# A Householder loop with an unscaled next row, a front part two graphs deeper, side work divided anew, and sign counting in pieces

## The chip, the cores and the metric

The kernel runs as one program on the 8 cores of a Trainium2 chip. Each core has five engines that run side by side: PE (matrix products, results into PSUM), DVE (vector), ACT (scalar functions), POOL (general, without access to PSUM) and SP (which here issues the transfers). The cores share nothing in this kernel: each takes 16 of the 128 graphs, and each solves the same 120x120 eigenproblem for itself. The metric is the time on the device in microseconds (us) of the slowest core.

## The reference

x is (128, 120, 512), adj is a (120, 120) adjacency. What matters here:

```python
degv = A.sum(axis=0) + A.sum(axis=1) - jnp.diagonal(A)
Ln = dinv[:, None] * (jnp.diag(degv) - A) * dinv[None, :]     # dinv = degv ** -0.5
_, U = jnp.linalg.eigh(Ln)
agg = jnp.einsum('vn,bvd->bnd', U, relu(layernorm(x)))
h = jax.nn.relu(agg @ W1 + b1)
...                                     # a non-local block, then U turned back, then a second layer
```

The eigenvectors U stand at the head: no graph can go past the first product before they are there. Only the layer norm, relu and the product with W1, which need no U, can be done ahead (U acts on the nodes, W1 on the channels).

## The kernel before, in words

A core works in four stages, one block of instructions per engine each. (1) A short stage makes the Laplacian. (2) The Householder stage turns it into a tridiagonal matrix in `STEPS` = 118 steps. (3) The search stage finds the 120 eigenvalues by counting signs of pivots in three rounds (`ROUNDS` = 2, and a first one on a grid), and solves for the vectors. (4) The graph stage takes the 16 graphs in quads through both layers.

**One Householder step** (loop over j, lines 222 to 392). The current row x of the matrix is kept on all 120 partitions (`rowx`, two buffers), the matrix in `mat`, the product of the reflections in `qt`. DVE takes the norm (L337, accumulated into s2), the column form of the row (L339), sign and mask (L341, L345); ACT the square root (L281); DVE 1/norm (L350), nbeta (L356, the first element is x1 + nbeta), the vector as a column `v_column` (L361), ab (L363), off (L365) and the reciprocals of both in one instruction (L367). PE has meanwhile made y = matrix times the row (L254, it waits for `hh_xcol` of POOL L225 and for the matrix). Then DVE takes vy = v.y (L371), and the products of columns cs, half, vyh and nt (L374 to L379). ACT scales y by 1/off (`y_scaled`, L289) and the row by 1/ab (`vn_row`, L290). DVE makes nh (L383), the next row as x*nt - y_scaled (L388) and u_row (L391), in this order. PE adds the two outer products of u_row and vn_row to the matrix in PSUM (L270, L271), ACT copies it back (L295). Beside it `qt` is turned: PE L263, ACT L299, POOL L217. PE also runs products on zeros (`warm_products`, L61) which nobody reads: 20 ahead of the loop, 2 and 3 in each step.

Every engine does its instructions in the order of the code; a wait of one instruction holds all behind it. Instructions of one engine that need each other's result also wait on a semaphore, as `dve.wait_ge(hh["off"], n)` ahead of L367.

**The search stage** (lines 440 to 840). In each of the three rounds DVE runs a recurrence over 60 rows of a table of pivots (L666, L671; 16 or 24 shifts wide), after POOL has filled the rows from `HEAD` = 8 on (L475). Then DVE writes the signs of the whole table (L683), PE counts them (L513) and pairs the two halves (L516), and DVE goes on with L690. Beside the rounds stand, in a fixed order on PE, ACT and POOL, five pieces of weight preparation and the front part of the graphs: `SIDE_OF` says which stand ahead of which count on PE. One graph of the front part: ACT sum and square (L1042, L1044), POOL four small products and a power (L1051 to L1059), ACT relu into `front_h` (L1064), PE transposes into `front_t` (L1088), ACT copies them to `front_ht` (L1075), PE multiplies by W1 (L1097), ACT stores (L1082). There is one buffer of each. The first instructions of DVE in the stage are the batch-norm constants (`prep_dve`, L1294 to L1299).

## Time and profile before

| | us |
|---|---|
| median of 3 runs | 874.58 (874.57 to 875.45) |
| the profiled execution | 874.57 |
| its span, core 7, the slowest | 871.7 |
| spans of the 8 cores | 865.2 to 871.7 |
| Householder loop on core 7, from 33.5 | to 360.1 |
| search stage on core 7, from 362.4 | to about 530 |

The profiled execution took 874.57 us, of which 2.9 lie around the span of its slowest core. A profile's times count from the first instruction of a core. In a timeline a row is: start, duration, engine, line, what was done, output<-inputs, shape, and in brackets how long the engine had been idle and what ended that.

### The profile page before, as it was taken

The page shows a single profiled execution, that of the slowest core. Times are in us where ns is not written, and L with a number is a line of the kernel's source. Part 1 is how long each engine was busy: PE and PEld are TensorE (multiplying, and loading weights), DVE is VectorE, ACT ScalarE, POOL GpSimd, SP SyncE. Part 2 cuts the span into 40 slices and gives each one's busy share as a digit, 9 for nine tenths or more (in the row PEclk, how much of TensorE's full clock was granted, in tenths as well). Part 3 has the DMA queues.
Part 4 walks back from the last instruction along what each step waited for, and adds up shares of the span by engine and source line. Part 5 has one row for each costly group of instructions (what it writes and reads, how often), then busy time and mean ns, then how long its engine had stood idle before and what let it go on. Part 6 is the DMA issues. An engine that isn't in the chain of part 4 may idle for free. (4 is left out here: it accounts for less than half of the span.)

```text
span 871.7 us, 15329 instructions; the slowest of 8 cores (865.2 to 871.7 us)
## 1 busy us (share of the span) xinstructions
PE 735.8 (84%) x3862; PEld 524.2 (60%) x3862; DVE 653.7 (75%) x4398; ACT 337.5 (39%) x1065; POOL 207.9 (24%) x712
## 2 busy tenths in 40 slices
PE   0599999999999999566668617879999999999797
PEld 0476666666777777446454513547766776676485
DVE  1479999999999999894899985765467367546515
ACT  0234444444444444337173501334334334333321
POOL 0145555555444444313131100000000000000000
...
DMA packets 11218, 18.04 MB, mean 21 GB/s; under 512 B 2441, under 2 KB 3075, under 8 KB 11131
## 3 DMA queue, kind: packets, MB, share of 16 engines
...
## 5 line engine op out<-in xcount | busy, mean ns | idle before, releaser
L61 PE MATMUL hh_warm<-idle 128*128 128x256 bf16 x610 | 112.8, 287 | 21.2 <-DVE junk L310 21.2
L61 PEld LDWEIGHTS hh_warm<-idle 128*128 128x128 bf16 x610 | 52.4, 102 | 39.4 <-DVE junk L310 21.4
L671 DVE SCALAR_TENSOR_TENSOR pivot_table<-q_inv,fold_noff,pivot_table 120x12 f32<-120x12 f32 (+1 forms) x354 | 68.8, 236 | 0.0
L289 ACT ACTIVATE y_scaled<-hh_y,off_and_ab_inv 120x119 f32<-120x119 f32 (+58 forms) x118 | 36.8, 312 | 74.4 <-DVE junk_y L371 74.4
L1407 POOL TENSOR_TENSOR rs<-ve,half_power 120x1 f32<-120x1 f32 x16 | 8.8, 548 | 226.3 <-DVE ve L1747 226.3
L270 PE MATMUL hh_matrix<-u_row,vn_row 1*120 1x120 f32 x236 | 56.7, 321 | 7.0 <-DVE u_row L391 3.7
L666 DVE RECIPROCAL q_inv<-pivot_table 120x12 f32<-120x12 f32 (+1 forms) x354 | 59.6, 210 | 0.1
L281 ACT ACTIVATE hh_c_norm<-hh_c_s,half_power 120x1 f32<-120x1 f32 x118 | 34.8, 295 | 61.4 <-DVE junk L337 61.4
L270 PEld LDWEIGHTS hh_matrix<-u_row,vn_row 1*120 1x120 f32 x236 | 34.4, 183 | 38.1 <-DVE u_row L391 38.1
L254 PE MATMUL hh_y<-mat_a,hh_c_xcol 120*120 120x120 f32 x236 | 56.1, 321 | 1.2 <-POOL hh_c_xcol L225 1.2
L217 POOL TENSOR_TENSOR qt<-qt,q_add 120x120 f32<-120x120 f32 x118 | 53.0, 449 | 15.9 <-ACT q_add L299 9.3
L1097 PE MATMUL front_y<-w,front_ht 128*120 128x128 f32 x128 | 31.1, 420 | 19.5 <-ACT front_ht L1075 19.5
L254 PEld LDWEIGHTS hh_y<-mat_a,hh_c_xcol 120*120 120x120 f32 x236 | 35.1, 188 | 19.0 <-ACT mat_a L295 10.3
L266 PE MATMUL hh_matrix<-mat_a,ident 120*120 120x120 f32 x236 | 45.7, 276 | 0.0
L271 PE MATMUL hh_matrix<-vn_row,u_row 1*120 1x120 f32 x236 | 45.1, 271 | 0.0
L295 ACT ACTIVATE mat_a<-hh_matrix 120x118 f32<-120x118 f32 (+58 forms) x118 | 26.0, 220 | 42.2 <-PE hh_matrix L271 42.2
L299 ACT ACTIVATE q_add<-hh_r,hh_c_vcn 120x120 f32<-120x120 f32 x118 | 42.0, 356 | 0.2
L1097 PEld LDWEIGHTS front_y<-w,front_ht 128*120 128x120 f32 x128 | 26.4, 300 | 24.7 <-ACT front_ht L1075 24.7
L1611 ACT ACTIVATE prob<-bank,nmax 128x256 f32<-128x256 f32 x64 | 29.5, 473 | 27.5 <-DVE nmax L1719 27.5
L223 POOL TENSOR_TENSOR hh_c_alpha<-row_even,nudges 120x1 f32<-120x1 f32 x59 | 21.9, 371 | 64.4 <-DVE row_even L388 35.8
L1643 ACT ACTIVATE z_t<-bank 128x480 f32<-128x480 f32 x32 | 18.0, 576 | 48.7 <-PE bank L1527 24.1
L266 PEld LDWEIGHTS hh_matrix<-mat_a,ident 120*120 120x120 f32 x236 | 35.6, 192 | 0.0
...
## 6 DMA issues: line engine op xcount, KB each, us to landing
...
```

Of the source, the lines that this page charges most:

```text
L61: nc.tensor.matmul(bank[:, 0:WARM_COLUMNS], idle[:, 0:P], idle[:, 0:WARM_COLUMNS], start=True, stop=True)
L217: G.tensor_tensor(qt[:, :], qt[:, :], q_add[:, :], ALU.subtract).then_inc(hh["qt"], 1)
L254: nc.tensor.matmul(ps_y[0:N, 0:N], c["xcol"][:, 0:1].to_broadcast([N, N]), mat[:, 0:N], start=True, stop=True).then_inc(hh["y"], 1)
L266: nc.tensor.matmul(ps_m[0:N, 0:N], ident[0:N, 0:N], mat[:, 0:N], start=True, stop=False)
L270: nc.tensor.matmul(ps_m[0:N, 0:N], vn_row[:, :], u_row[:, 0:N], start=False, stop=False)
L271: nc.tensor.matmul(ps_m[0:N, 0:N], u_row[:, :], vn_row[:, 0:N], start=False, stop=True).then_inc(hh["upd"], 1)
L281: A(c["norm"][:, :], c["s2"][:, :], ACT.Sqrt, bias=keep.half_power[0:N, 4:5]).then_inc(hh["norm"], 1)
L289: A(ys[:, rest], ps_y[0:N, rest], ACT.Copy, scale=pair_inv[:, 0:1]).then_inc(hh["ys"], 1)
L299: A(q_add[:, :], ps_r[0:N, 0:N], ACT.Copy, scale=c["vcn"][:, 0:1]).then_inc(hh["qm"], 1)
L666: V.reciprocal(qinv[g][:, 0:per], table[:, i - 1, part[g]]).then_inc(s_inv[g], 1)
L671: V.scalar_tensor_tensor(table[:, i, part[g]], qinv[g][:, 0:per], fold_e2[:, i - 1:i], table[:, i, part[g]], ALU.mult, ALU.add).then_inc(s ...
L1097: last = nc.tensor.matmul(front.yb[0:N, 0:HID], htf[:, c, :], w1[:, c, :], start=(c == 0), stop=(c == DC - 1))
```

## The change

**In the Householder step.** y is now the product with the row divided by its norm: POOL makes `xunit` = xcol * 1/norm (a new instruction, it waits for 1/norm of DVE), and PE waits for it. The next row is x*gain - y, straight from PSUM, with gain = vy/ab: ACT's `y_scaled` is gone, and the row carries a factor that is taken out of diagonal and off-diagonal after the loop (`unscale`). ACT makes vn_row as soon as 1/ab is there. On DVE, turn and s2m become one instruction, ab and off become one, only ab is inverted, cs and half go, and `shares` (norm/2ab and nbeta/2ab, one instruction on two elements) comes between the reciprocal and vy. The next row is issued ahead of nh. PE makes the copy of the matrix ahead of the product for qt. There are 3 zero products in place of 2 in the first 32 steps, and 8 more ahead of the loop.

**In the search stage.** The batch-norm constants go from the head of the stage to the ends of rounds 0 and 1, POOL's share of them behind its table of round 1. POOL fills the table in two pieces. The signs are written in pieces of one PE product each (2 in round 0, 3 in the others), and PE counts each as it comes. The front part has two buffers of `front_h`, `front_t` and `front_ht`, its statistics run three graphs ahead in place of two, and PE transposes graph g+1 ahead of the product of graph g. Graphs are divided 5, 6, 5 over the three rounds in place of 6, 6, 4.

```diff
-SIDE_OF = [[("weight", 0)] + [("graph", g) for g in range(0, 6)],
-           [("weight", 1)] + [("graph", g) for g in range(6, 12)],
-           [("weight", 2), ("weight", 3), ("weight", 4)] + [("graph", g) for g in range(12, B)]]
-SCALED_BY = [7, 13, B]
+SIDE_OF = [[("weight", 0)] + [("graph", g) for g in range(0, 5)],
+           [("weight", 1)] + [("graph", g) for g in range(5, 11)],
+           [("weight", 2), ("weight", 3), ("weight", 4)] + [("graph", g) for g in range(11, B)]]
+LEAD = 3
+SCALED_BY = [4 + LEAD, 10 + LEAD, B]
+ROWS_BY = [24, HALF_N]
...
+WARM_MIDDLE, WARM_LATE, LONG_ROWS = 2, 3, 32
...
+                pool.wait_ge(hh["inv"], n)
+                pool.wait_ge(hh["xcol"], n)
+                G.tensor_tensor(c["xunit"][:, :], c["xcol"][:, :], inv_row[:, j:j + 1], ALU.mult).then_inc(hh["xunit"], 1)
...
+            warm(8)
...
-                pe.wait_ge(hh["xcol"], n)
-                nc.tensor.matmul(ps_y[0:N, 0:N], c["xcol"][:, 0:1].to_broadcast([N, N]), mat[:, 0:N],
+                pe.wait_ge(hh["xunit"], n)
+                nc.tensor.matmul(ps_y[0:N, 0:N], c["xunit"][:, 0:1].to_broadcast([N, N]), mat[:, 0:N],
...
-                warm(2)
+                warm(WARM_MIDDLE if j >= LONG_ROWS else WARM_MIDDLE + 1)
...
-                act.wait_ge(hh["vy"], n)
-                A(ys[:, rest], ps_y[0:N, rest], ACT.Copy, scale=pair_inv[:, 0:1]).then_inc(hh["ys"], 1)
-                A(vn_row[:, rest], rowx[j % 2][0:1, rest], ACT.Copy, scale=pair_inv[0:1, 1:2]).then_inc(hh["vn"], 1)
+                act.wait_ge(hh["rcp"], n)
+                act.wait_ge(hh["v0"], n)
+                A(vn_row[:, rest], rowx[j % 2][0:1, rest], ACT.Copy, scale=c["iab"][0:1, 0:1]).then_inc(hh["vn"], 1)
...
-                V.tensor_scalar(c["turn"][:, :], c["mask"][:, :], -2.0, 1.0, ALU.mult, ALU.add)
-                V.scalar_tensor_tensor(c["s2m"][:, :], c["mask"][:, :], HUGE, c["s2"][:, :], ALU.mult, ALU.add)
...
+                V.scalar_tensor_tensor(parts[:, 1:3], if_masked[:, :], c["mask"][:, 0:1], facts[:, 0:2],
+                                       ALU.mult, ALU.add).then_inc(hh["turn"], 1)
...
-                V.scalar_tensor_tensor(ab, c["alpha"][:, :], c["nbeta"][:, 0:1], c["s2m"][:, :],
-                                       ALU.mult, ALU.add)
-                V.tensor_tensor(off, c["turn"][:, :], c["nbeta"][:, :], ALU.mult).then_inc(hh["off"], 1)
-                dve.wait_ge(hh["off"], n)
-                V.reciprocal(pair_inv[:, :], pivot_pair[:, :, j]).then_inc(hh["rcp"], 1)
+                dve.wait_ge(hh["turn"], n)
+                V.scalar_tensor_tensor(ab_and_off, parts[:, 0:2], nbeta, parts[:, 2:4], ALU.mult, ALU.add)\
+                    .then_inc(hh["ab"], 1)
+                dve.wait_ge(hh["ab"], n)
+                V.reciprocal(c["iab"][:, :], ab).then_inc(hh["rcp"], 1)
+                dve.wait_ge(hh["rcp"], n)
+                V.tensor_scalar(shares[:, :], facts[:, 2:4], c["iab"][:, 0:1], 0.5, ALU.mult, ALU.mult)\
+                    .then_inc(hh["shares"], 1)
...
-                dve.wait_ge(hh["ys"], n)
-                dve.wait_ge(hh["nt"], n)
-                V.scalar_tensor_tensor(nxt[:, rest], x[:, rest], c["nt"][:, 0:1], ys[:, rest],
-                                       ALU.mult, ALU.subtract).then_inc(hh["x"], 1)
...
-            prep.dve(dve)
...
+                    prep.dve_variance(dve)
                 elif it == 1:
+                    prep.dve_norm(dve)
...
-                V.tensor_scalar(negative[:, 0:HALF_N * wide].rearrange("p (s c) -> p s c", c=wide), table[:, :, 0:wide],
-                                0.0, None, ALU.is_lt).then_inc(s_signs, 1)
-                link(V.scalar_tensor_tensor(middle[:, 0:wide], middle[:, 0:wide], -HUGE, qi[:, 0:wide], ALU.max, ALU.add))
+                rows_each = count_rows(wide)
+                for k in range(HALF_N // rows_each):
+                    some = slice(k * rows_each, (k + 1) * rows_each)
+                    if k == HALF_N // rows_each - 1:
+                        link(V.scalar_tensor_tensor(middle[:, 0:wide], middle[:, 0:wide], -HUGE, qi[:, 0:wide], ALU.max, ALU.add))
+                    V.tensor_scalar(negative[:, 0:HALF_N * wide].rearrange("p (s c) -> p s c", c=wide)[:, some, :],
+                                    table[:, some, 0:wide], 0.0, None, ALU.is_lt).then_inc(s_signs, 1)
```

The order of the instructions on DVE in step j = 2, from `v_column` (the vector as a column) to `u_row`, with the semaphores that each waits for, before:

```order
90 L361 SCALAR_TENSOR_TENSOR v_column_even<-ident,hh_c_nbeta,hh_c_xcol 120x1 [waits hh_xcol,hh_nbeta]
91 L363 SCALAR_TENSOR_TENSOR off_and_ab<-hh_c_alpha,hh_c_nbeta,hh_c_s2m 120x1
92 L365 TENSOR_TENSOR off_and_ab<-hh_c_turn,hh_c_nbeta 120x1
93 L367 RECIPROCAL off_and_ab_inv<-off_and_ab 120x2 [waits hh_off]
94 L371 SCALAR_TENSOR_TENSOR junk_y,hh_c_vy<-hh_y,row_even 120x117 [waits hh_v0,hh_y]
95 L374 TENSOR_TENSOR hh_c_cs<-off_and_ab_inv 120x1 [waits hh_rcp]
96 L375 SCALAR_TENSOR_TENSOR hh_c_half<-off_and_ab_inv,hh_c_nbeta 120x1
97 L377 SCALAR_TENSOR_TENSOR hh_c_vyh<-hh_c_vy,off_and_ab_inv 120x1 [waits hh_vy]
98 L379 TENSOR_TENSOR hh_c_nt<-hh_c_vy,hh_c_cs 120x1 [waits hh_cs]
99 L383 SCALAR_TENSOR_TENSOR hh_c_nh<-hh_p,hh_c_half,hh_c_vyh 120x1 [waits hh_p,hh_vyh]
100 L388 SCALAR_TENSOR_TENSOR row_odd<-row_even,hh_c_nt,y_scaled 120x117 [waits hh_nt,hh_ys]
101 L391 SCALAR_TENSOR_TENSOR u_row<-row_even,hh_c_nh,hh_p 1x117 [waits hh_nh]
```

and now (`one_s_norm_nbeta` holds 1, s2, norm and nbeta, `alpha_turn_s2m_zero` alpha, turn, s2m and 0):

```order
89 L379 SCALAR_TENSOR_TENSOR v_column_even<-ident,one_s_norm_nbeta,hh_c_xcol 120x1 [waits hh_xcol,hh_nbeta]
90 L382 SCALAR_TENSOR_TENSOR ab_and_off<-alpha_turn_s2m_zero,one_s_norm_nbeta 120x2 [waits hh_turn]
91 L385 RECIPROCAL hh_c_iab<-ab_and_off 120x1 [waits hh_ab]
92 L387 TENSOR_SCALAR shares<-one_s_norm_nbeta,hh_c_iab 120x2 [waits hh_rcp]
93 L392 SCALAR_TENSOR_TENSOR junk_y,hh_c_vy<-hh_y,row_even 120x117 [waits hh_v0,hh_y]
94 L395 TENSOR_TENSOR hh_c_gain<-hh_c_vy,hh_c_iab 120x1 [waits hh_vy]
95 L397 TENSOR_TENSOR hh_c_vyh<-hh_c_vy,shares 120x1 [waits hh_shares]
96 L399 SCALAR_TENSOR_TENSOR row_odd<-row_even,hh_c_gain,hh_y 120x117 [waits hh_gain]
97 L403 SCALAR_TENSOR_TENSOR hh_c_nh<-hh_p,shares,hh_c_vyh 120x1 [waits hh_p,hh_vyh]
98 L406 SCALAR_TENSOR_TENSOR u_row<-row_even,hh_c_nh,hh_p 1x117 [waits hh_nh]
```

Between `v_column` and vy (`junk_y`) stood ab, off and the reciprocal, the last of them waiting for off right ahead of it; now stand ab_and_off, the reciprocal and shares there, and the last two each wait for the one right ahead. Between vy and the next row stood five instructions, now two; nh, which stood ahead of the row, stands behind it, right before u_row, which waits for it.

On PE, the same step, before:

```order
24 L254 MATMUL hh_y<-mat_a,hh_c_xcol 120x120
25 L258 MATMUL hh_p<-mat_a,v_column_even 120x120
26 L263 MATMUL hh_r<-qt,v_column_even 120x120
27 L266 MATMUL hh_matrix<-mat_a,ident 120x120
28 L61 MATMUL hh_warm<-idle 128x256 x2
29 L270 MATMUL hh_matrix<-u_row,vn_row 120x120
30 L271 MATMUL hh_matrix<-vn_row,u_row 120x120
```

and now:

```order
25 L266 MATMUL hh_y<-mat_a,hh_c_xunit 120x120
26 L270 MATMUL hh_p<-mat_a,v_column_even 120x120
27 L273 MATMUL hh_matrix<-mat_a,ident 120x120
28 L277 MATMUL hh_r<-qt,v_column_even 120x120
29 L64 MATMUL hh_warm<-idle 128x256 x3
30 L282 MATMUL hh_matrix<-u_row,vn_row 120x120
31 L283 MATMUL hh_matrix<-vn_row,u_row 120x120
```

The product into `hh_matrix` has moved ahead of that into `hh_r`, and a third product on zeros (this is one of the first 32 steps) stands ahead of the outer products.

On PE at the end of round 0's side work, up to the count and the pairing, before:

```order
975 L1097 MATMUL front_y<-w,front_ht 120x128 x4
976 L1088 MATMUL front_t<-ident,front_h 128x120 x4
977 L1097 MATMUL front_y<-w,front_ht 120x128 x4
978 L1088 MATMUL front_t<-ident,front_h 128x120 x4
979 L513 MATMUL tri_b<-negative_pivots,pair_bf 120x480 x2
980 L516 MATMUL tri_a<-middle_pivot,pair 120x16
```

and now:

```order
974 L1138 MATMUL front_t<-ident,front_h 128x120 x4
975 L1150 MATMUL front_y<-w,front_ht 120x128 x4
976 L1138 MATMUL front_t<-ident,front_h 128x120 x4
977 L1150 MATMUL front_y<-w,front_ht 120x128 x4
978 L538 MATMUL tri_b<-negative_pivots,pair_bf 120x480 x2
979 L542 MATMUL tri_a<-middle_pivot,pair 120x16
```

The transposes of the next graph stand ahead of the product of this one; one graph fewer stands ahead of the count (5 products with W1 in place of 6).

## Rows read from the trace of the kernel before

**Rows 1.** The page: busy us of all engines; of one line, mean ns, idle before.
```profile
PE 735.8 (84%) x3862; PEld 524.2 (60%) x3862; DVE 653.7 (75%) x4398; ACT 337.5 (39%) x1065; POOL 207.9 (24%) x712
...
L254 PE MATMUL hh_y<-mat_a,hh_c_xcol 120*120 120x120 f32 x236 | 56.1, 321 | 1.2 <-POOL hh_c_xcol L225 1.2
```

**Rows 2.** Spans and granted TensorE clock (1.000 is 2.4 GHz) of two cores.
```profile
core 2: 865.2 us, clock 0.932
...
core 7: 871.7 us, clock 0.913
```

**Rows 3.** Stretches of core 7: busy us and instructions of PE, PEld, DVE, ACT, POOL; clock; DMA.
```profile
33.70:64.40 30.70, 28.94 (x131) 22.68 (x132) 24.43 (x209) 11.32 (x39) 12.44 (x41) 0.56 0.01 1
64.40:360.00 295.60, 283.64 (x1868) 204.20 (x1868) 285.89 (x2743) 142.49 (x549) 150.56 (x549) 1.00 0.01 2
209.79:212.45 2.66, 2.62 (x19) 1.87 (x17) 2.59 (x26) 1.30 (x5) 1.45 (x6) 1.00 0.01 3
```

**Rows 4.** Timeline, DVE, one Householder step (j = 60): start, duration, line, tiles.
```profile
209.79 0.20 DVE L337 SCALAR_TENSOR_TENSOR junk<-row_even 120x59 f32<-120x59 f32 x1
...
210.44 0.14 DVE L351 TENSOR_TENSOR hh_c_nsign<-hh_c_norm,hh_c_sign 120x1 f32<-120x1 f32 x1
...
210.57 0.15 DVE L354 SCALAR_TENSOR_TENSOR hh_c_s2m<-hh_c_mask,hh_c_s 120x1 f32<-120x1 f32 x1
210.63 0.21 DVE L356 SCALAR_TENSOR_TENSOR hh_c_nbeta<-hh_c_s2sign,hh_c_inv,hh_c_nsign 120x1 f32<-120x1 f32 x1
210.88 0.24 DVE L361 SCALAR_TENSOR_TENSOR v_column_even<-ident,hh_c_nbeta,hh_c_xcol 120x1 f32<-120x1 f32 x1
211.04 0.21 DVE L363 SCALAR_TENSOR_TENSOR off_and_ab<-hh_c_alpha,hh_c_nbeta,hh_c_s2m 120x1 f32<-120x1 f32 x1
211.18 0.15 DVE L365 TENSOR_TENSOR off_and_ab<-hh_c_turn,hh_c_nbeta 120x1 f32<-120x1 f32 x1
211.36 0.17 DVE L367 RECIPROCAL off_and_ab_inv<-off_and_ab 120x2 f32<-120x2 f32 x1
211.44 0.22 DVE L371 SCALAR_TENSOR_TENSOR junk_y<-hh_y,row_even 120x59 f32<-120x59 f32 x1
211.59 0.08 DVE L371 DVE_READ_ACCUMULATOR junk_y<-hh_y,row_even 120x1 f32 x1
...
211.92 0.22 DVE L383 SCALAR_TENSOR_TENSOR hh_c_nh<-hh_p,hh_c_half,hh_c_vyh 120x1 f32<-120x1 f32 x1
212.07 0.28 DVE L388 SCALAR_TENSOR_TENSOR row_odd<-row_even,hh_c_nt,y_scaled 120x59 f32<-120x59 f32 x1
212.26 0.26 DVE L391 SCALAR_TENSOR_TENSOR u_row<-row_even,hh_c_nh,hh_p 1x59 f32<-1x59 f32 x1
212.45 0.20 DVE L337 SCALAR_TENSOR_TENSOR junk<-row_odd 120x58 f32<-120x58 f32 x1
```

**Rows 5.** Timeline of the same step: ACT, PE and POOL.
```profile
211.71 0.31 ACT L289 ACTIVATE y_scaled<-hh_y,off_and_ab_inv 120x59 f32<-120x59 f32 x1 [0.60 <-DVE junk_y L371]
...
210.90 0.47 PE L254 MATMUL hh_y<-mat_a,hh_c_xcol 120*120 120x120 f32 x2
...
210.22 0.19 POOL L225 TENSOR_TENSOR hh_c_xcol<-hh_c_xsum,nudges 120x1 f32<-120x1 f32 x1
```

**Rows 6.** Timeline, DVE: another instruction with a column as scalar, two elements.
```profile
422.75 0.23 DVE L704 TENSOR_SCALAR low_edge<-ranks,scal 120x2 f32<-120x2 f32 x1
```

**Rows 7.** Waits of DVE from 360 to 450 us: total, times, longest.
```profile
DVE total L690 <- PE tri_a L516: 13.0, 1, 13.0
```

**Rows 8.** Three graphs of the front part: busy times as in rows 3.
```profile
398.98:411.27 12.29, 8.58 (x36) 7.46 (x36) 3.65 (x24) 8.60 (x23) 4.18 (x15) 0.50 0.00 0
```

**Rows 9.** Timeline, DVE at the head of the search stage.
```profile
362.42 0.15 DVE L1294 TENSOR_SCALAR bn<-bn 120x1 f32<-120x1 f32 x1 [1.81 <-PEq L205]
363.31 0.16 DVE L1296 TENSOR_TENSOR bn<-bn 120x1 f32<-120x1 f32 x1 [0.74 <-POOL bn L1281]
...
364.28 0.22 DVE L575 TENSOR_SCALAR noff_row<-noff_row 120x120 f32<-120x120 f32 x1
```

More of the change, by code:

```diff
@@ L176, in _ @@
             link(nc.vector.memset(noff_row[:, :], 0.0))
-    names = ["x", "sq", "xsum", "xcol", "sign", "norm", "s2sign", "nsign", "nbeta", "v0", "vcol", "off", "rcp", "cs", "vn", "y",
-             "vy", "nt", "ys", "p", "nh", "u", "vcn", "r", "vyh", "qm", "qt", "upd", "mat", "first", "begin"]
+    names = ["x", "sq", "xsum", "xcol", "xunit", "sign", "mask", "norm", "s2sign", "nsign", "inv", "nbeta", "v0", "vcol",
+             "turn", "ab", "rcp", "shares", "y", "vy", "gain", "p", "nh", "vn", "u", "vcn", "r", "vyh", "qm", "qt",
+             "upd", "mat", "first", "begin"]
     hh = {n: sem("hh_" + n) for n in names}
     c = {n: sb("hh_c_" + n, [N, 1]) for n in (
-        "s2", "xsum", "xcol", "alpha", "sign", "mask", "norm", "inv", "s2sign", "s2m", "turn", "nsign", "nbeta", "cs", "half",
-        "vy", "vyh", "nt", "nh", "vcn")}
+        "xsum", "xcol", "xunit", "sign", "mask", "s2sign", "nsign", "iab", "vy", "vyh", "gain", "nh", "vcn")}
+    facts, parts = sb("one_s2_norm_nbeta", [N, 4]), sb("alpha_turn_s2m_zero", [N, 4])
+    s2, norm, nbeta = facts[:, 1:2], facts[:, 2:3], facts[:, 3:4]
+    alpha = parts[:, 0:1]
+    if_masked, shares = sb("if_masked", [N, 2]), sb("shares", [N, 2])
     vcols = [sb("v_column_even", [N, 1]), sb("v_column_odd", [N, 1])]
     rowx = [sb("row_even", [N, N]), sb("row_odd", [N, N])]
-    mat, ys = mats[0], sb("y_scaled", [N, N])
+    mat = mats[0]
     junk, junk_x, junk_y = (sb(n, [N, N]) for n in ("junk", "junk_x", "junk_y"))
     nudges = sb("nudges", [N, N + 1])
-    pivot_pair, pair_inv = sb("off_and_ab", [N, 2, N]), sb("off_and_ab_inv", [N, 2])
+    pivot_pair, inv_row, unscale = sb("ab_and_off", [N, 2, N]), sb("norm_inv_row", [N, N]), sb("unscale", [N, N])
     q_add = sb("q_add", [N, N])
@@ L259, in _ @@
                                  start=True, stop=True).then_inc(hh["p"], 1)
+                nc.tensor.matmul(ps_m[0:N, 0:N], ident[0:N, 0:N], mat[:, 0:N], start=True, stop=False)
                 if j:
@@ L280, in root @@
                 act.wait_ge(hh["sq"], j + 1)
-                A(c["norm"][:, :], c["s2"][:, :], ACT.Sqrt, bias=keep.half_power[0:N, 4:5]).then_inc(hh["norm"], 1)
+                A(norm, s2, ACT.Sqrt, bias=keep.half_power[0:N, 4:5]).then_inc(hh["norm"], 1)
             root(0)
@@ L643, in beside_pairing @@
                     also(V.memset(outward[:, :], 1.0))
+                    dve.wait_ge(s_signs, sum(HALF_N // count_rows(w) for w in [GRID] + ROUNDS * [2 * SHIFTS]))
                     also(V.tensor_copy(table[:, last_half, 0:WIDEST], ends_raw[:, :]))
```

140 lines of the change are left out of this document (87 added, 53 removed).

## Prediction

> **What bounds the kernel now.** I read the page first: PE is busy for 84% of the span, DVE for 75%, and neither says which of them sets the time [rows 1]. Next the cores: the slowest, core 7, needs 871.7 us, core 2 needs 865.2 [rows 2], so 6.5 us hang on something that differs between cores. Then the stretches of core 7. The loop of 118 steps runs from 33.5 to 360.1 us, 37% of the span. In its first 30.7 us the granted clock is 0.56 on average, so TensorE is mostly at 1.2 GHz; after that it is 1.00 up to the end of the loop, with PE busy in 283.6 of 295.6 us [rows 3]. Then one step from the middle, instruction by instruction, on DVE [rows 4] and on the others [rows 5]. The step lasts 2.66 us, from one L337 to the next, and both PE (2.62) and DVE (2.59) seem full [rows 3]. But a busy row is not a limit: part of PE's work are products on zeros. What ends last is seen from the starts. On DVE every instruction starts either 0.07 to 0.09 us before the one ahead ends (L361 to L363, L363 to L365, L367 to L371, L383 to L388, L388 to L391, L391 to L337), or, where it needs that one's result, 0.03 to 0.04 us after it (L356 to L361: 0.21 long, 0.25 apart; L365 to L367: 0.15 long, 0.18 apart) [rows 4]. So DVE never waits for another engine by more than the reading error, and the loop is DVE's own chain. PE's product y is a close second: it ends at 211.37, and L371, which needs it, starts at 211.44 [rows 4, 5].
>
> **The DVE chain of one step, before and after.** I use the two spacings: independent = duration less 0.08, dependent = duration plus 0.03.
>
> Up to nbeta (L356) nothing moves: it starts 0.19 after L351 (0.14 long), whose result it needs, so merging turn and s2m frees a slot (L354 to L356: 0.06) that was not the limit, and the merged instruction, which has a column as scalar and so lasts some 0.21 as L363 does, takes it again [rows 4].
>
> From nbeta to vy (L371): before 0.25 + 0.16 + 0.14 + 0.18 + 0.08 = 0.81. After: v_column 0.25, ab_and_off 0.16, then the reciprocal needs ab_and_off (0.21 + 0.03 = 0.24), shares needs the reciprocal (0.17 + 0.03 = 0.20), and vy stands behind shares. The nearest row to shares, a tensor_scalar on two elements with a column as scalar, lasts 0.23 [rows 6], so it holds DVE for 0.15. Sum 1.00, which is 0.19 more. One dependent hand-over less (off) saves 0.08; one more (shares) costs 0.27.
>
> From vy to the next L337: before 1.01, in which the row (L388) starts 0.63 after vy. It stood behind nh and behind ACT's y_scaled, which ends at 212.02, 0.05 before the row starts [rows 4, 5]. After: the accumulator is read by vy + 0.23, gain needs it (0.27), the row needs gain (0.15 + 0.03), so it starts at 0.45, and 0.18 is won. But nh now stands behind it (0.20 later), u_row needs nh (0.22 + 0.03), and the next L337 follows u_row by 0.19. Sum 0.45 + 0.20 + 0.25 + 0.19 = 1.09, which is 0.08 more than before. What waits for the row is only L337, and that stands behind u_row in DVE's order either way: the earlier row is an earlier result which nobody can use.
>
> Together 0.27 more here. With longer rows the row instructions grow alike in both orders; in the last steps y, not DVE, is last ahead of vy by some 0.05 before, which leaves a little less. I take 0.25 for the mean: 118 x 0.25 = **29.5 us more**. Bounds: if shares lasts 0.15 like a plain column product and the accumulator is there at once, 0.15 a step, 18 us; if the merged turn also pushes nbeta by 0.06 and the read of PSUM in the row costs 0.02, 0.33 a step, 39 us.
>
> **The rest of the loop.** xunit needs 1/norm, which DVE issues right ahead of L351 (so at 210.37, and some 0.16 long); a POOL product of columns takes 0.19 [rows 5], so it lands near 210.8. PE starts y at 210.90, held by the matrix: nothing, with 0.1 to spare. If that cover went, y would still have the 0.19 by which vy is later. vn_row leaves the tail and can't be last. On PE the third product on zeros and the moved copy lie in the idle that DVE's longer step opens. The six more memsets ahead of the loop and the division by the scale behind it cost some 0.3 and 0.2 us, estimates from the spacing of 0.07 for small instructions.
>
> **The clock at the start.** Core 2 has clock 1.00 where core 7 has 0.56, and gets through more instructions [rows 2, 3]. Before the clock fell on core 7, PE had stood idle for 1.2 us in front of the first y [rows 1]. The 8 new zero products lie there. The likeliest is that all cores keep 2.4 GHz: the slowest core then looks like core 2, 871.7 - 865.2 = **6.5 us less**. From below: 0, if a core still falls.
>
> **The search stage.** DVE waits 13.0 us for the first pairing [rows 7], since PE counts only behind six graphs. Three graphs take 12.29 us, 4.10 each, in which ACT is busy for 8.60 / 3 = 2.87 [rows 8]. With a graph more in flight ACT is the limit: 2.9 plus what it still waits for POOL's chain, which I put at 0.2 to 0.3, so 3.1. Five of these in place of six of 4.1, with the last product now behind the last transposes (some 2 us later), end 6 us earlier: **6.0 us less**. The constants which leave the head of the stage (362.42 to 364.28 in [rows 9]) shorten only a wait that is there anyway, and four of them come back at the end of round 1, where DVE is last: 364.28 - 363.31 = 0.97 more. Signs in pieces add starts to DVE, 0.2 in each of rounds 1 and 2, and take PE's earlier counts off the end of round 2, 0.3 less. Round 2 has one graph more on PE at 3.1 each against four at its pace of before, about even: 0.5 more. Sum for the stage -6.0 + 1.0 + 0.4 - 0.3 + 0.5 = **4.4 us less**; bounds 1 and 8.
>
> **The sum.** 874.6 + 29.5 - 6.5 - 4.4 + 0.5 = **893.7 us**, from the profiled execution's own 874.57, which is also the median to 0.01.
>
> **The rivals.** (1) *Count decides, not dependence.* Four instructions that hold DVE for 0.07 each go (s2m, off, cs, half) and one of 0.15 comes: 0.13 less in a step, 15 us, and the time is 874.6 - 15.3 - 10.4 = 849. It decides if the gaps of 0.25 and 0.18 in [rows 4] belong to the instructions and not to their waits. Against it: L361 follows L356, 0.21 long, by 0.25; L388 follows L383, 0.22 long, by 0.15 [rows 4]. The Trainium skill, VectorE: DVE Perf Modes, section Rules for kernel authors, says to minimise the count of operations and not the semaphores, and in section The DRAIN you can't avoid that a semaphore cost nothing extra in its measurement of long copies; by that rule, the time would be this rival's. The trace disagrees for short instructions, by those 0.10 us. Chance 0.07.
> (2) *y is the real limit.* If vy was held by y and not by DVE's order (they are 0.07 apart), shares hides and only the later u_row, 0.08, is paid: 9.4 us. Time 874.6 + 9.4 - 10.4 = 873.6, within 0.2% of before. Against it: L371 starts 0.08 after L367, the spacing of an unheld pair. Chance 0.09.
> (3) *The clock falls in the loop.* A step has 0.25 us more idle for PE from step 32 on. Should a core drop to 1.2 GHz there, steps would take what those of core 7's first 30.7 us do: 209 DVE instructions at 25 a step (22 and 3 reads of the accumulator) are 8.4 steps, 3.7 us each [rows 3]. 80 steps of 3.7 in place of 2.9 cost 64 us, time 958. Against it: 0.25 of 2.9 is little beside the 1.2 us ahead of the first y. Chance 0.04.
> (4) The forecast, 883 to 906. Chance 0.80.
>
> **Numbers.** Range 872 to 906: from rival (2) to the loop's upper part without a clock gain. A measurement can tell about 0.2% from no change. Faster by more: 0.07 and half of (2), 0.12. Same: 0.05. Slower: 0.83.
>
> **What would show it.** Right: in the new trace shares starts 0.20 after the reciprocal and vy 0.15 after shares, u_row 0.25 after nh, a mid-loop step near 2.93, PE idle ahead of the outer products; no clock of 0.5 in the first 30 us on any core; the first pairing wait near 9 us. Wrong: if vy starts right behind y, if the step is 2.66 or less, or if the wait moves onto POOL's xunit.

## The result, and the profile after

The changed kernel takes 908.33 us in the median of 12 runs (895.17 to 943.62), the kernel before beside it 874.38 (869.51 to 882.51). The ratio is 1.034, with a 95% interval of 1.029 to 1.039: slower. The direction was as forecast; the time was forecast as 893.7 with 906 as its upper end, so the median lies 2.3 us above the range. The profiled execution took 895.65 us. In 10 of the 12 runs one pair of neighbouring cores or more stood at a longer time (some 906 us; in two of these runs pairs stood at 926 or 940) and the others at some 892, and in the other 2 all eight stood at 890 to 894; the execution in the profile is one of those two, and the experiments compare the cores outside such pairs.

The page: engines, then the two groups that answer to the idle time in [rows 1].

```profile
PE 703.5 (79%) x3902; PEld 512.0 (57%) x3902; DVE 678.1 (76%) x4059; ACT 313.8 (35%) x947; POOL 205.3 (23%) x833
...
L282 PE MATMUL hh_matrix<-u_row,vn_row 1*120 1x120 f32 x236 | 51.2, 296 | 65.5 <-DVE u_row L406 65.5
...
L266 PE MATMUL hh_y<-mat_a,hh_c_xunit 120*120 120x120 f32 x236 | 55.0, 315 | 0.6 <-POOL hh_c_xunit L237 0.6
```

The new wait is there as foretold: PE now stands idle for 65.5 us in front of the outer products, until DVE has written u_row. In front of y it waits 0.6 us in all, in place of 1.2, so the new xunit holds nobody. Cores (fastest, slowest):

```profile
core 0: 890.8 us, clock 0.949
...
core 5: 893.8 us, clock 0.942
```

The stretches that answer to [rows 3], on core 5 (columns as there):

```profile
30.00:60.00 30.00, 24.33 (x167) 18.25 (x165) 25.69 (x185) 9.20 (x31) 10.85 (x48) 1.00 0.10 36
60.00:383.00 323.00, 263.42 (x1860) 203.73 (x1860) 303.13 (x2377) 120.29 (x432) 147.59 (x649) 1.00 0.01 2
222.22:225.20 2.98, 2.41 (x17) 1.87 (x17) 2.80 (x24) 1.11 (x4) 1.37 (x6) 1.00 0.02 5
```

No core starts the loop below a clock of 1.00, and it holds up to the loop's end. PE is busy in only 2.41 of the 2.98 us of a step; before it was 2.62 of 2.66.

One step, DVE, the same step (j = 60) as in [rows 4]:

```profile
222.22 0.20 DVE L355 SCALAR_TENSOR_TENSOR junk<-row_even 120x59 f32<-120x59 f32 x1
...
223.12 0.22 DVE L374 SCALAR_TENSOR_TENSOR one_s_norm_nbeta<-hh_c_s2sign,norm_inv_row,hh_c_nsign 120x1 f32<-120x1 f32 x1
223.37 0.24 DVE L379 SCALAR_TENSOR_TENSOR v_column_even<-ident,one_s_norm_nbeta,hh_c_xcol 120x1 f32<-120x1 f32 x1
223.54 0.21 DVE L382 SCALAR_TENSOR_TENSOR ab_and_off<-alpha_turn_s2m_zero,one_s_norm_nbeta 120x2 f32<-120x2 f32 x1
223.78 0.16 DVE L385 RECIPROCAL hh_c_iab<-ab_and_off 120x1 f32<-120x1 f32 x1
223.98 0.23 DVE L387 TENSOR_SCALAR shares<-one_s_norm_nbeta,hh_c_iab 120x2 f32<-120x2 f32 x1
224.12 0.21 DVE L392 SCALAR_TENSOR_TENSOR junk_y<-hh_y,row_even 120x59 f32<-120x59 f32 x1
224.25 0.08 DVE L392 DVE_READ_ACCUMULATOR junk_y<-hh_y,row_even 120x1 f32 x1
224.37 0.16 DVE L395 TENSOR_TENSOR hh_c_gain<-hh_c_vy,hh_c_iab 120x1 f32<-120x1 f32 x1
...
224.57 0.28 DVE L399 SCALAR_TENSOR_TENSOR row_odd<-row_even,hh_c_gain,hh_y 120x59 f32<-120x59 f32 x1
224.76 0.21 DVE L403 SCALAR_TENSOR_TENSOR hh_c_nh<-hh_p,shares,hh_c_vyh 120x1 f32<-120x1 f32 x1
225.01 0.26 DVE L406 SCALAR_TENSOR_TENSOR u_row<-row_even,hh_c_nh,hh_p 1x59 f32<-1x59 f32 x1
225.20 0.20 DVE L355 SCALAR_TENSOR_TENSOR junk<-row_odd 120x58 f32<-120x58 f32 x1
```

PE and POOL in that step, which answer to [rows 5]:

```profile
222.44 0.43 PE L282 MATMUL hh_matrix<-u_row,vn_row 1*120 1x120 f32 x2 [0.91 <-DVE u_row L406]
...
223.39 0.47 PE L266 MATMUL hh_y<-mat_a,hh_c_xunit 120*120 120x120 f32 x2
```
```profile
223.04 0.19 POOL L237 TENSOR_TENSOR hh_c_xunit<-hh_c_xcol,norm_inv_row 120x1 f32<-120x1 f32 x1 [0.20 <-DVE norm_inv_row L367]
```

nbeta (L374) starts 0.90 after the step's first instruction, before it was 0.84; from nbeta to vy (L392) it is 1.00, before 0.81; from vy to the next step 1.08, before 1.01. shares (L387) starts 0.20 after the reciprocal, vy 0.14 after shares, the row (L399) 0.45 after vy, u_row (L406) 0.25 after nh. xunit ends at 223.23 and y starts at 223.39, behind the products on zeros: there was cover. From the first to the last even row, 116 steps, core 5 needs 348.9 us (all cores: 348.6 to 349.0), before it needed 316.4 (316.1 to 321.3; the longest are cores 4 and 7, which start at half the clock). That is 3.008 against 2.728 us a step, 0.28 more in the mean, or **33.0 us** over 118 steps. The step shown is 0.32 longer (2.98 against 2.66); over stretches of 13 steps on core 5 the difference is 0.19 at the start, up to 0.35 in the middle and 0.20 at the end.

The search stage, DVE, its first and second pairing, which answer to [rows 7]:

```profile
436.92 0.17 DVE L721 TENSOR_SCALAR total<-tri_a 120x16 f32<-120x16 f32 x1 [7.21 <-PE tri_a L542]
...
483.28 0.18 DVE L721 TENSOR_SCALAR total<-tri_a 120x24 f32<-120x24 f32 x1
```

The first pairing is waited for 7.2 us (6.9 on core 7, which had 13.0 before). From the last even row of the loop to it there are 53.8 us, before 59.8 on the same core; over the eight cores it is 53.2 to 53.8 in place of 59.6 to 60.8, which is 6.5 less in the mean. From the first pairing to the second there are 46.3 to 46.4 us in place of 45.2 to 46.2 (45.7 on core 5), and from the second to the third 40.0 in place of 40.5.

### The profile page after: what moved, and what is told of

Same layout as the page of the kernel before. It is cut to its first block and busy times, and to the rows that moved or that the text cites. A ratio compares the mean times of both kernels' runs of the same rounds, so it can differ in the third digit from the quotient of the medians.

```text
span 893.8 us, 15208 instructions; the slowest of 8 cores (890.7 to 893.8 us)
## 1 busy us (share of the span) xinstructions
PE 703.5 (79%) x3902; PEld 512.0 (57%) x3902; DVE 678.1 (76%) x4059; ACT 313.8 (35%) x947; POOL 205.3 (23%) x833
## 5 line engine op out<-in xcount | busy, mean ns | idle before, releaser
L282 PE MATMUL hh_matrix<-u_row,vn_row 1*120 1x120 f32 x236 | 51.2, 296 | 65.5 <-DVE u_row L406 65.5
L293 ACT ACTIVATE one_s_norm_nbeta<-one_s_norm_nbeta,half_power 120x1 f32<-120x1 f32 x118 | 35.0, 296 | 136.8 <-DVE junk L355 136.8
L64 PEld LDWEIGHTS hh_warm<-idle 128*128 128x128 bf16 x650 | 54.9, 99 | 39.4 <-DVE junk L328 22.4
L693 DVE RECIPROCAL q_inv<-pivot_table 120x12 f32<-120x12 f32 (+1 forms) x354 | 59.6, 209 | 0.1
L266 PE MATMUL hh_y<-mat_a,hh_c_xunit 120*120 120x120 f32 x236 | 55.0, 315 | 0.6 <-POOL hh_c_xunit L237 0.6
L266 PEld LDWEIGHTS hh_y<-mat_a,hh_c_xunit 120*120 120x120 f32 x236 | 33.5, 180 | 19.3 <-ACT mat_a L307 11.8
L1150 PE MATMUL front_y<-w,front_ht 128*120 128x128 f32 x128 | 25.1, 358 | 18.4 <-ACT y_all L1104 17.6
L233 POOL TENSOR_TENSOR hh_c_xcol<-hh_c_xsum,nudges 120x1 f32<-120x1 f32 x118 | 22.3, 189 | 61.2 <-DVE junk_x L357 61.2
L1150 PEld LDWEIGHTS front_y<-w,front_ht 128*120 128x120 f32 x128 | 21.6, 250 | 22.3 <-issue 21.3
L283 PEld LDWEIGHTS hh_matrix<-vn_row,u_row 1*120 1x120 f32 x236 | 33.6, 180 | 0.0
```

Source lines behind the costliest of these rows:

```text
L64: nc.tensor.matmul(bank[:, 0:WARM_COLUMNS], idle[:, 0:P], idle[:, 0:WARM_COLUMNS], start=True, stop=True)
L266: nc.tensor.matmul(ps_y[0:N, 0:N], c["xunit"][:, 0:1].to_broadcast([N, N]), mat[:, 0:N], start=True, stop=True).then_inc(hh["y"], 1)
L282: nc.tensor.matmul(ps_m[0:N, 0:N], vn_row[:, :], u_row[:, 0:N], start=False, stop=False)
L283: nc.tensor.matmul(ps_m[0:N, 0:N], u_row[:, :], vn_row[:, 0:N], start=False, stop=True).then_inc(hh["upd"], 1)
L693: V.reciprocal(qinv[g][:, 0:per], table[:, i - 1, part[g]]).then_inc(s_inv[g], 1)
L1150: last = nc.tensor.matmul(front.yb[0:N, 0:HID], htf[g % 2][:, c, :], w1[:, c, :], start=(c == 0), stop=(c == DC - 1))
```

## The experiments

The power stage of some expectations is the graph stage, the one with TensorE's densest work.

**1. The kernel again.** 

> The changed kernel once more, nothing edited. Its profiled execution took 895.65 us, but the median of its runs is 908.3, and in most of them one pair of cores (0 and 1, 2 and 3, or 6 and 7) needed some 905 us at a mean granted clock of .920 to .926 where the other cores needed 891 to 894 at .942 to .949. Theory (the clock falls for a stretch inside the Householder loop on a pair of cores): the slow pair's windows show a granted clock of 0.5 for some 50 us of the loop, about 13 steps of 3.7 to 4.0 us in place of 3.0, and nothing elsewhere. Rival (the lower clock lies where TensorE's rate does not matter, and the 13 us come from another stage): the slow pair's loop lasts as long as that of the other cores, 349 us for 116 steps, and the difference is in the search stage or behind it.


Measured: 896.1 us (895.57 to 896.61, 4 runs), kernel before 873.66; ratio 1.026 (1.024 to 1.028). No pair was at 906 in any of them, nor in the 12 executions of the three kernels run with it. So the change itself costs **22.4 us**, and the 12 us on top come or don't come with the occasion. Where they lie was not to be seen here; experiments 5, 10 and 12 show it.

**2. More products on zeros in the loop.** 

> The changed kernel with more products on zeros in every step: four behind r in place of three and two, three behind the outer products as before. What it computes is the same. Theory (the median of 908 is a clock that falls in the loop, because PE stands idle for a longer share of a step than before): PE's idle time in a step shrinks by about 0.2 us, no pair of cores shows a clock under .94, and the runs come together at 893 to 896 us. Rival (the fall has nothing to do with PE's idle time in a step): the runs spread as before, with a median near 908. Second rival (the extra product delays the outer products or y): each step is 0.05 to 0.1 us longer, 6 to 12 us in all, and the time is 901 to 908 with clean clocks.


```diff
-WARM_MIDDLE, WARM_LATE, LONG_ROWS = 2, 3, 32
+WARM_MIDDLE, WARM_LATE, LONG_ROWS = 4, 3, 0
```
Measured: 895.83 us (895.29 to 896.17), 3.006 us a step. The product more costs nothing (PE's idle time in front of the outer products is 0.69 in place of 0.91 in a step), and since no pair fell in either kernel, the question of the clock stayed open.

**3. The search stage alone.** 

> The changed kernel with the old Householder loop put back (old row, old order on the engines, none of the 8 products on zeros ahead of it): only the deeper front part, the divided side work and the counting in pieces are left of the change. Theory: 4.4 to 6 us less than before, so 868.5 to 870, with the wait of DVE for the first pairing at some 7 us in place of 13.0 and all else alike. Rival (the earlier front part is given back later in the stage, since the side work now comes at the end of round 1): within 1 us of before.


```diff
 (the changed kernel, householder stage of the kernel before)
-            warm(8)
-                pe.wait_ge(hh["xunit"], n)
+                pe.wait_ge(hh["xcol"], n)
 ...
```
Measured: 867.15 us (867.03 to 868.71), ratio 0.993 (0.992 to 0.995): **6.5 us less**. Nothing is given back later. The cores differ as before, 860.6 us on core 2 and 864.5 on core 7, since the low clock at the loop's start is back (0.60 on core 6 from 33 to 63 us, 1.00 on core 2).

**4. The loop alone.** 

> The kernel before with the new Householder loop alone (its 8 products on zeros ahead of the loop included): old front part, old side work, old counting. Theory (dependent starts on DVE set the step): 0.28 us more a step, 33 us more over 118 steps, less up to 5 us for a cold start of the loop that no longer happens: 903 to 908 where the clock holds through the loop, and some 13 us more where it falls in it. Rival (the loop's new order costs little by itself and the search stage meets it badly): under 10 us more than before.


```diff
 (the kernel before, householder stage of the changed kernel)
+            warm(8)
-                pe.wait_ge(hh["xcol"], n)
+                pe.wait_ge(hh["xunit"], n)
 ...
```
Measured: 902.87 us (902.2 to 903.29), ratio 1.034 (1.032 to 1.035): **29.2 us more**, 3.007 us a step. With experiment 3, -6.5 + 29.2 = +22.7, and together they are +22.4: the two halves add up, and no effect of one on the other is seen. (The loop's half has the 8 products on zeros in it.)

**5. shares behind vy.** 

> The changed kernel with shares moved from in front of vy to right behind it. The same instructions, the same number of them, the same result; only the wait of shares for the reciprocal, and its turn, no longer stand ahead of vy. Theory (a dependent start costs its place in the chain): vy starts 0.08 after the reciprocal in place of 0.34, the accumulator's read then covers the reciprocal's hand-over, gain starts some 0.04 later behind shares, so 0.2 us less a step and 24 us less in all: 872 to 875. Rival (the count of instructions decides, so that their order does not matter): 896, no change. Second rival (y is the limit once DVE is early): vy is held by PE's y, and the step gains less than 0.1 us: 884 or more.


```diff
-                dve.wait_ge(hh["rcp"], n)
-                V.tensor_scalar(shares[:, :], facts[:, 2:4], c["iab"][:, 0:1], 0.5, ALU.mult, ALU.mult)\
...
                 dve.wait_ge(hh["y"], n)
                 dve.wait_ge(hh["v0"], n)
                 V.scalar_tensor_tensor(junk_y[:, rest], ps_y[0:N, rest], 1.0, x[:, rest], ALU.mult, ALU.mult,
...
+                dve.wait_ge(hh["rcp"], n)
+                V.tensor_scalar(shares[:, :], facts[:, 2:4], c["iab"][:, 0:1], 0.5, ALU.mult, ALU.mult)\
...
```
Measured: 886.06 us in all, since in each of the 4 runs a pair or more stood at 883; the other cores needed 869.2 to 872.9, where the changed kernel's need 890.7 to 893.8: **some 21 us less by the order of two instructions**. A step takes 2.819 us, 0.189 less, which is 22.3 us over 118 steps. DVE and then PE, j = 64:

```profile
222.50 0.16 DVE L385 RECIPROCAL hh_c_iab<-ab_and_off 120x1 f32<-120x1 f32 x1
222.62 0.21 DVE L388 SCALAR_TENSOR_TENSOR junk_y<-hh_y,row_even 120x55 f32<-120x55 f32 x1
222.76 0.08 DVE L388 DVE_READ_ACCUMULATOR junk_y<-hh_y,row_even 120x1 f32 x1
222.76 0.22 DVE L391 TENSOR_SCALAR shares<-one_s_norm_nbeta,hh_c_iab 120x2 f32<-120x2 f32 x1
222.89 0.15 DVE L394 TENSOR_TENSOR hh_c_gain<-hh_c_vy,hh_c_iab 120x1 f32<-120x1 f32 x1
223.02 0.16 DVE L396 TENSOR_TENSOR hh_c_vyh<-hh_c_vy,shares 120x1 f32<-120x1 f32 x1
```
```profile
222.11 0.47 PE L266 MATMUL hh_y<-mat_a,hh_c_xunit 120*120 120x120 f32 x2
```

vy starts 0.12 behind the reciprocal. The unheld spacing is 0.08; PE's y ended at 222.58, 0.04 before it. Rival 1, that the count decides, falls: the instructions are the same. The y of rival 2 is real, but begins to hold only here, and by 0.04.

**6. nh ahead of the row as well.** 

> The kernel of the experiment above, and nh also moved ahead of the next row, so that u_row has only the row between it and nh. Theory: from vyh on the chain is nh 0.18, row 0.14, u_row 0.20, next step 0.19, which is 0.71, as it is with the row first (row 0.08, nh 0.19, u_row 0.25, next step 0.19): no difference to the experiment above beyond 0.03 us a step, 3 us. Rival (the early row is worth something, as the change supposes): 0.1 to 0.2 us a step more, 12 us or more above it.


The edit against experiment 5:
```diff
-                dve.wait_ge(hh["gain"], n)
-                V.scalar_tensor_tensor(nxt[:, rest], x[:, rest], c["gain"][:, 0:1], ps_y[0:N, rest],
...
                 dve.wait_ge(hh["vyh"], n)
                 dve.wait_ge(hh["p"], n)
                 V.scalar_tensor_tensor(c["nh"][:, :], ps_p[0:N, j + 1:j + 2], shares[:, 1:2], c["vyh"][:, :],
...
+                dve.wait_ge(hh["gain"], n)
+                V.scalar_tensor_tensor(nxt[:, rest], x[:, rest], c["gain"][:, 0:1], ps_y[0:N, rest],
...
```
Measured: 2.819 us a step, the other cores at 870.4 to 873.3 us (886.86 with the pairs). The place of the next row is worth nothing either way, as the theory says: what the change makes early is waited for by nobody who could start.

**7. Old loop, new search stage, 8 products on zeros.** 

> The old Householder loop with the new search stage (867.15 us), and only the 8 products on zeros between the first product and the loop added. Theory (the idle time of PE in front of the first y starts the stretch at half the clock): no core shows a low clock at the loop's start, each core's mean clock is above .94, and the slowest core gains 4 to 6 us: 861 to 863. Rival (the fall at the start has another cause, or only costs a core that is not the slowest): within 1 us of 867.


The edit against experiment 3:
```diff
+            warm(8)
```
Measured: a pair or more at 870 to 876 us in 10 of 11 runs and at 905 to 908 in the other, so 876.37; the other cores at 858.3 to 865.7, where experiment 3 has 858.4 to 866.0. In the profile all cores but one start the loop at 1.00, that one is at 0.94. What it gains can't be read from this; experiment 9 can.

**8. cs ahead of vy, in the kernel before.** 

> The kernel before with one instruction moved: cs, a product of two columns that waits for the reciprocal, stands ahead of vy in place of behind it. The same instructions, the same result. Theory (a dependent start ahead of vy costs its full place): vy starts 0.34 after the reciprocal's start in place of 0.08, of which 0.07 comes back behind vy, where cs is gone: 0.16 to 0.2 us more a step, 19 to 24 us more than before. Rival (count decides): no difference. Second rival (vy was held by PE's y anyway): under 0.1 us a step, under 10 us.


```diff
+                dve.wait_ge(hh["rcp"], n)
+                V.tensor_tensor(c["cs"][:, :], pair_inv[:, 1:2], pair_inv[:, 0:1], ALU.mult).then_inc(hh["cs"], 1)
                 dve.wait_ge(hh["y"], n)
                 dve.wait_ge(hh["v0"], n)
                 V.scalar_tensor_tensor(junk_y[:, rest], ps_y[0:N, rest], 1.0, x[:, rest], ALU.mult, ALU.mult,
...
-                dve.wait_ge(hh["rcp"], n)
-                V.tensor_tensor(c["cs"][:, :], pair_inv[:, 1:2], pair_inv[:, 0:1], ALU.mult).then_inc(hh["cs"], 1)
```
Measured: 2.92 us a step (2.909 to 2.927) against 2.73, so 0.19 more, some 22 us; 906.32 us with the pairs, the other cores at 885.6 to 890.1, before at 864 to 873. DVE:

```profile
223.90 0.17 DVE L367 RECIPROCAL off_and_ab_inv<-off_and_ab 120x2 f32<-120x2 f32 x1
224.10 0.16 DVE L370 TENSOR_TENSOR hh_c_cs<-off_and_ab_inv 120x1 f32<-120x1 f32 x1
224.18 0.22 DVE L373 SCALAR_TENSOR_TENSOR junk_y<-hh_y,row_even 120x57 f32<-120x57 f32 x1
```

The reciprocal starts at 223.90, cs 0.20 later, vy 0.08 after that: 0.28 where [rows 4] have 0.08. So a dependent instruction ahead of vy costs its full place in a kernel in which nothing else is new.

**9. The products on zeros alone.** 

> The kernel before with nothing changed but 8 products on zeros between the loop's first product and its first y. Theory (the term of the clock at the start, as the two experiments with and without them on the new search stage suggest, 864.5 against 861.0 for the slowest core): no core starts the loop at half the clock, and 4 to 5 us less than before. Rival (the 6.5 us of the prediction are the whole gap between the slowest and the fastest core): 6 to 7 us less. Second rival (nothing): within 1 us of before.


```diff
                 .then_inc(hh["first"], 1)
+            warm_products(nc, idle, ps_w, 8)
```
Measured: 869.0, 869.49, 869.62 and 870.73 us in the 4 of 10 runs without a pair (median 869.6); the kernel before in its 16 of 29 such runs 870.9 to 875.4, median 874.1. **4.5 us less.** The interval of all runs (0.993 to 1.007) can't tell that; the cores can. In the profile all eight are granted 1.00 from 30 to 60 us, where the kernel before had 0.60 to 1.00, and they now stand together, where [rows 2] have 865.2 and 871.7:

```profile
core 3: 865.1 us, clock 0.928
...
core 7: 867.1 us, clock 0.924
```

**10. A candidate.** 

> A candidate: the new search stage, the 8 products on zeros, and the old Householder loop with only the two mergers of the change that put no dependence on the chain: turn and s2m in one instruction, ab and off in one, one reciprocal of both as before. Theory (dependent starts count): ab_and_off to the reciprocal is 0.24 and v_column to it 0.16, so 0.40 in place of 0.48, and nbeta is pushed by 0.06 as in the changed kernel: 0.02 less a step, 2 us less than the same kernel without the mergers, which comes to 861 to 863 where no pair of cores runs at a lower clock and some 875 where one does. Rival (count decides): two instructions fewer, 0.14 less a step, 16 us.


The edit against experiment 7, the two mergers:
```diff
-                V.tensor_scalar(c["turn"][:, :], c["mask"][:, :], -2.0, 1.0, ALU.mult, ALU.add)
-                V.scalar_tensor_tensor(c["s2m"][:, :], c["mask"][:, :], HUGE, c["s2"][:, :], ALU.mult, ALU.add)
+                V.scalar_tensor_tensor(parts[:, 1:3], if_masked[:, :], c["mask"][:, 0:1], facts[:, 0:2],
...
-                V.scalar_tensor_tensor(ab, c["alpha"][:, :], c["nbeta"][:, 0:1], c["s2m"][:, :],
-                       ALU.mult, ALU.add)
-                V.tensor_tensor(off, c["turn"][:, :], c["nbeta"][:, :], ALU.mult).then_inc(hh["off"], 1)
+                V.scalar_tensor_tensor(pivot_pair[:, :, j], parts[:, 0:2], c["nbeta"][:, 0:1], parts[:, 2:4], ALU.mult, ALU.add)\
```
Measured: 875.66 us (14 runs); the 4 runs without a pair 864.02 to 864.6, the 7 in which the pairs stand at 870 to 874.5 give 875.4 to 876.6, and 3 are longer still. A step takes 2.734 to 2.742, not less than the 2.722 to 2.731 of the same kernel without the mergers: my 0.02 less was 0.01 more, and by count it should have been 0.14 less. Where no pair falls it is 10 us under the kernel before, and it is equal to it in the median. Here the trace has both kinds of core in one execution. Core 3, then core 4:

```profile
60.00:350.00 290.00, 281.14 (x1823) 200.85 (x1823) 279.97 (x2467) 138.92 (x536) 147.21 (x537) 1.00 0.01 2
...
530.00:560.00 30.00, 25.29 (x97) 14.56 (x96) 20.67 (x47) 11.47 (x37) 1.10 (x2) 1.00 0.00 1
...
620.00:860.00 240.00, 223.24 (x1076) 158.97 (x1074) 134.10 (x373) 81.37 (x201) 8.53 (x13) 1.00 0.08 25
```
```profile
60.00:350.00 290.00, 281.03 (x1822) 200.55 (x1823) 279.99 (x2466) 139.62 (x536) 147.67 (x537) 1.00 0.01 2
...
530.00:560.00 30.00, 26.63 (x86) 15.66 (x85) 17.23 (x37) 10.74 (x35) 0.55 (x1) 0.81 0.00 1
...
620.00:860.00 240.00, 229.86 (x1106) 164.57 (x1106) 135.90 (x368) 83.19 (x208) 10.11 (x15) 0.99 0.07 21
```

Up to 350 us they are alike. From 530 us on core 4 is granted 0.81, also from 590 to 610, and behind 620 both are at 1.0 again but for a hundredth. The same product of 512 columns takes 1.02 and 1.22 us:

```profile
529.67 1.02 PE L1490 MATMUL bank<-w,hid 128*120 128x512 f32 x2
```
```profile
532.26 1.22 PE L1490 MATMUL bank<-w,hid 128*120 128x512 f32 x2
```

The first product of the graph stage, on core 3 and on core 4:

```profile
518.98 0.45 PE L1484 MATMUL bank<-u,y_all 120*128 120x120 f32 x2 [0.40 <-PEq L448]
```
```profile
520.92 0.52 PE L1484 MATMUL bank<-u,y_all 120*128 120x120 f32 x2 [0.32 <-PEq L448]
```

DVE in both, where the first and the second quad of graphs end: 13.60 us later in the first, 13.60 in the second.

```profile
612.78 0.66 DVE L1827 SCALAR_TENSOR_TENSOR work_a<-gram_l,ident 120x480 f32<-120x480 f32 x1 [2.11 <-ACT gram_l L1688]
...
690.93 0.66 DVE L1827 SCALAR_TENSOR_TENSOR work_a<-gram_l,ident 120x480 f32<-120x480 f32 x1 [2.11 <-ACT gram_l L1688]
```
```profile
626.38 0.66 DVE L1827 SCALAR_TENSOR_TENSOR work_a<-gram_l,ident 120x480 f32<-120x480 f32 x1 [2.11 <-ACT gram_l L1688]
...
704.53 0.66 DVE L1827 SCALAR_TENSOR_TENSOR work_a<-gram_l,ident 120x480 f32<-120x480 f32 x1 [2.11 <-ACT gram_l L1688]
```

Core 4 was 1.94 us behind when the stage began, so it loses 11.7 us in the first quad and none in the second. Experiment 5 shows the same place (clock 0.81 on core 3 from 545 to 620 us, 0.98 on core 0, loops of 326.9 and 327.0 us).

**11. TensorE kept busy ahead of the graph stage.** 

> The candidate above with more products on zeros just ahead of the power stage: 40 in the 12 us in which PE waits for the eigenvectors, and 18 in place of 12 behind the product with qt. Theory (the pair that loses 13 us does so because TensorE comes out of a long idle time into its densest stage): the first 6 us of that stage run at 1.0 in place of 0.5, 1 to 3 us less than the candidate, and no pair shows 0.81 in the 80 us that follow. Rival (the 0.81 is set by the load of the stage itself and not by what PE did before it): the pairs show 0.81 as often as without them, and their time is as long, or longer by the 20 us or so in which TensorE is now busy too. Second rival (the products delay what waits behind them): 1 to 3 us more.


The edit against experiment 10:
```diff
-WARM_TAIL, WARM_END, WARM_LAST = 12, 4, 12
+WARM_TAIL, WARM_END, WARM_LAST = 18, 4, 12
+WARM_GAP = 40
...
                     last.then_inc(s_natural, 1)
+                    warm_products(nc, keep.idle, ps_a, WARM_GAP)
```
Measured: 875.34 us (14 runs), 863.95 in the only run without a pair, 13 of 14 with one. Core 7 and then core 3 of one execution, at the start of the graph stage:

```profile
522.00:526.00 4.00, 3.29 (x12) 1.65 (x13) 1.87 (x3) 0.38 (x1) 0.00 (x0) 1.00 1.05 248
```
```profile
522.00:526.00 4.00, 3.22 (x4) 0.84 (x3) 0.69 (x1) 0.00 (x0) 0.00 (x0) 0.50 0.90 254
530.00:560.00 30.00, 26.64 (x85) 15.70 (x85) 17.17 (x37) 10.82 (x35) 0.55 (x1) 0.81 0.00 1
```

On core 7 the stage now starts at full clock, in experiment 10 it was 0.50 there. That is worth about 1 us, as the theory had it: the cores outside a pair stand at 859.1 us in the median (58 of them), in experiment 10 at 860.2 (70). On core 3 the stage starts at 0.50 in spite of the new products, and cores 0, 1, 2, 4 and 5 are granted 0.81 from 522 us on. So more work for TensorE ahead of the stage doesn't prevent the 0.81. It does not clear idle time of it altogether: 5 to 6 us of waiting remain around 510 us, on core 7, which doesn't fall, as on core 0, which does.

**12. The same in the changed kernel.** 

> The changed kernel with the same products on zeros ahead of the power stage. Theory (idle time ahead of the stage brings the 0.81): 893 to 896 in every run. Rival (the load of the stage brings it): 906 to 909 in the runs in which the kernel before, too, shows pairs at 880 and above.


Measured: 908.36 us (6 runs): 895.38 once, 907.12 to 913.42 in the others. The rival, again. This profile is the only one with the changed kernel's loop and search stage in which pairs fall (2 and 3 at 910.4 and 911.2 us, 4 and 5 at 906.3 and 904.9, the others at 888.5 to 892.5). Core 4, then core 2:

```profile
560.00:590.00 30.00, 27.42 (x91) 16.55 (x89) 16.41 (x34) 10.17 (x34) 0.55 (x1) 0.80 0.07 18
...
660.00:720.00 60.00, 58.04 (x266) 40.15 (x265) 40.12 (x112) 22.29 (x58) 3.21 (x5) 1.00 0.11 34
```
```profile
560.00:590.00 30.00, 25.28 (x97) 14.80 (x97) 20.10 (x46) 10.84 (x35) 1.10 (x2) 1.00 0.00 1
...
660.00:720.00 60.00, 59.42 (x232) 40.46 (x232) 34.08 (x91) 19.59 (x49) 1.65 (x3) 0.81 0.13 33
```

All cores are at 1.00 through the loop, so the fall is not there in this kernel either. But it is not bound to the first quad: on core 2 it comes only near 595 us, 44 us into the graph stage, and lasts until about 760. From the first product of the stage on, that core needs 98.1 us for the first quad and 89.8 for the second, where core 0 needs 89.8 and 78.1; core 4 needs 106.0 and 78.2.

## Why the prediction was right in its reason and wrong in its size

| term | forecast | measured | from |
|---|---|---|---|
| loop, 118 steps | +29.5 | +33.0 | steps of 3.008 against 2.728 |
| clock at the loop's start | -6.5 | -4.5 | experiment 9 |
| search stage | -4.4 | -6.5 | experiment 3 |
| memsets, unscaling | +0.5 | not measured alone | |
| sum | +19.1 | +22.4 | experiment 1 |
| graph stage at 0.81 on a pair | none | +12 or more in 10 of 12 runs | median less experiment 1; place by experiments 10 and 12 |

The three measured terms give 22.0, which leaves 0.4 for the memsets and the unscaling.

*The step that failed.* The prediction has no term for TensorE's clock in the graph stage: its only rival on a falling clock, with a chance of 0.04, puts it in the loop. In 10 of 12 runs a pair of cores took some 12 us longer, and in the profiles with such a pair the loss lies in the graph stage, at a granted clock of 0.81. That put the median above the range; without it the kernel takes 896.1 us, inside it.

*The range.* Its upper end doesn't follow from its own bounds. The loop's upper part without a clock gain is 874.6 + 39 - 4.4 + 0.5 = 909.7 us, and not 906. A range to 909.7 would have held the median, but by luck, since none of its terms is the one that came.

*The loop.* The mechanism held in each of its rows: shares 0.20, vy 0.15 (measured 0.14), the row 0.45, u_row 0.25, no wait for xunit. Missed was nbeta. I wrote that up to it "nothing moves", and kept the 0.06 by which the merged turn pushes it for the upper bound; it moves by just that, in every step. 0.33 was my bound for that and a slower row together, 0.28 came, 0.25 was my value.

*The clock.* That the fall at the start goes was right. The size was wrong: I took the whole difference between cores 7 and 2, and the loop of core 7 is only 4.5 us longer than that of core 2 (321.3 against 316.8 us). The other 2.0 lie ahead of the loop and behind it. Nor does the gap ahead of the first y decide alone: PE waits 1.17 us there on each of the eight cores, and cores 2 and 5 keep 1.00. With the gap filled all eight do (experiment 9; seven of eight in experiment 7).

*The search.* The first pairing comes 6.5 us earlier after the loop, near my 6.0; on core 7 the wait itself shrank by 6.1. What I added behind it, 1.6 us, was too much: on core 5 the first round pays 0.6 and the second gains 0.5, so nearly nothing is left of it.

*The rivals.* Count (rival 1) falls by experiments 5, 8 and 10. The Trainium skill, VectorE: DVE Perf Modes, section Rules for kernel authors, counts operations and leaves semaphores out. For instructions of 0.15 to 0.25 us the runs disagree: one instruction's place alone moved the step by 0.19 us both ways. Rival 2 (y) isn't the limit in the changed kernel; with shares late it holds by 0.04. Rival 3 (clock) didn't come: behind the start of the loop no core of any profiled execution fell.

Open: why a pair falls. It came in these numbers of runs:

| occasion | old search stage | new search stage |
|---|---|---|
| the first result | 1 of 12 (by its time alone, 882.51) | 10 of 12 |
| experiments 1 to 4 | 1 of 7, 0 of 4 | 0 of 12 |
| experiments 5 to 8 (same chip) | 7 of 13, 4 of 4 | 19 of 19 |
| experiments 9 to 12 (another chip) | 13 of 29, 6 of 10 | 28 of 34 |

The occasion counts much, even on one and the same chip. On the three occasions on which it came often, it came more often with the new search stage. It isn't bound to the new loop (experiments 7 and 10 have the old one), nor to the new search stage (experiment 8 has the old one, 4 of 4), and more work ahead of the graph stage doesn't prevent it. That cores which arrive together fall more easily would fit the search stage; it isn't tested, since experiment 9 brings them together too, at 6 of 10, and no run tells it apart. Of the kernel before no fallen pair was profiled, so that its pairs at 880 us and above fall in the same place is not shown.
